# Layer-1 attention: context parts transposed by DMA from SBUF to SBUF, where the matrix engine transposed them through PSUM

## The edit

The four fills and their copies are gone from the three engines. In their place the DMA queue of SyncE, which so far only loaded the context here, issues two transposing transfers a batch, one for each part: it waits until GpSimd has written the whole part, then moves the 128 x 1536 fp16 tile (384 KB) as twelve 128 x 128 blocks into `T_hi` or `T_lo`. The first maximum of a batch waits for the high transfer, the first score product for the low one. The rows of the split context grow from 98 to 128 columns, padded with zeros, set once at the start. Two of the four weight buffers `P`, of which the loop used two, are dropped. The two fills' places in the rotation of the shared banks go too. In layer 0's statistics, two semaphores are merged into their neighbours. All 32 batches are issued unrolled by the queue.

```diff
-    FILL_AT = (2, 4, 10, 13)
-    FILL_EVAC = (4, 7, 12, 16)
-    FILL_DVE = (0, 2)
+    TW = 128
...
-        nat_hi = [carve(J * NATW // 2, fp16, KP).rearrange("p (j c) -> p j c", j=J) for _ in range(2)]
-        nat_lo = [carve(J * NATW // 2, fp16, KP).rearrange("p (j c) -> p j c", j=J) for _ in range(2)]
+        wide_hi = [carve(J * TW // 2, fp16) for _ in range(2)]
+        wide_lo = [carve(J * TW // 2, fp16) for _ in range(2)]
+        nat_hi, nat_lo = ([t[0:KP, :].rearrange("p (j c) -> p j c", j=J) for t in w] for w in (wide_hi, wide_lo))
...
-            return P[u % 4][:, :] if u in POOL_AT else ps[0:KP, SCORE[u % 4], 0:HQ]
+            return P[u // 2 % 2][:, :] if u in POOL_AT else ps[0:KP, SCORE[u % 4], 0:HQ]
...
-            if u in FILL_AT:
-                shared.append(("fill", FILL_AT.index(u), 1))
...
             eng.wait_ge(s["natA_lo"], NB)
+            def turn_c(b, k):
+                eng.wait_ge(s["natC_hi"], 2 * b + 2)
+                eng.dma_start_transpose(T_hi[k], wide_hi[k]).then_inc(s_turnH[k], 16)
+                eng.wait_ge(s["natC_lo"], 2 * b + 2)
+                eng.dma_start_transpose(T_lo[k], wide_lo[k]).then_inc(s_turnL[k], 16)
+
             load_c(0, 0)
             load_c(1, 1)
-            with eng.Fori(1, NB // 2) as i:
-                for k in range(2):
-                    load_c(2 * i + k, k)
+            eng.wait_ge(s["ploA"], 2 * NB)
+            for b in range(NB):
+                turn_c(b, b % 2)
+                if b + 2 < NB:
+                    load_c(b + 2, b % 2)
...
+            for t in wide_hi + wide_lo:
+                eng.memset(t, 0.0).then_inc(s["const"], 1)
+            eng.wait_ge(s["const"], n + 6)
...
-            def fill_evac_c(q, k, bank):
-                T = T_hi if q < 2 else T_lo
-                src = bank16(bank, fp16)[0:C1, 0:6 * 128].rearrange("p (j k) -> p j k", j=6)
-                eng.activation(T[k][0:C1, 6 * (q % 2):6 * (q % 2) + 6, 0:KP], src[:, :, 0:KP], ACT.Copy)\
-                   .then_inc(s["fevC"], 1)
...
-                eng.tensor_tensor(v3[:, 0, :, :], st[:, :, :, 1], st[:, :, :, 4], ALU.subtract).then_inc(s["smd"], 2)
-                eng.tensor_tensor(v3[:, 1, :, :], st[:, :, :, 2], st[:, :, :, 5], ALU.add).then_inc(s["smq"], 2)
-                eng.wait_ge(s["smd"], b + 1)
+                eng.tensor_tensor(v3[:, 0, :, :], st[:, :, :, 1], st[:, :, :, 4], ALU.subtract).then_inc(s["smq"], 1)
+                eng.tensor_tensor(v3[:, 1, :, :], st[:, :, :, 2], st[:, :, :, 5], ALU.add).then_inc(s["smq"], 1)
+                eng.wait_ge(s["smq"], b + 1)
...
-                    if u in FILL_EVAC and not last and FILL_EVAC.index(u) in FILL_DVE:
-                        q = FILL_EVAC.index(u)
-                        eng.wait_ge(s["fillC"], 4 * (b + 1) + q + 1)
-                        src = bank16(shared_bank("fill", q, 1 - k), fp16)[0:C1, 0:6 * 128].rearrange("p (j k) -> p j k", j=6)
-                        eng.tensor_copy((T_hi if q < 2 else T_lo)[1 - k][0:C1, 6 * (q % 2):6 * (q % 2) + 6, 0:KP],
-                                        src[:, :, 0:KP]).then_inc(s["fevC"], 1)
...
-            def fill_c(b, q, k, bank=None):
-                eng.wait_ge(s["natC_hi" if q < 2 else "natC_lo"], 2 * b + q % 2 + 1)
-                if bank is None:
-                    bank = shared_bank("fill", q, k)
-                    bank_free(eng, "fill", q, b)
-                src, dst = (nat_hi if q < 2 else nat_lo)[k], bank16(bank, fp16)
-                for i in range(6):
-                    mm = eng.transpose(dst[0:C1, 128 * i:128 * i + KP], src[:, 6 * (q % 2) + i, 0:C1],
-                                       idh[0:KP, 0:KP])
-                mm.then_inc(s["fillC"], 1)
-
...
-                if n < 2:
-                    eng.wait_ge(s["fevC"], 4 * b + n + 1)
+                if n == 0:
+                    eng.wait_ge(s_turnH[k], 16 * (b // 2) + 16 if isinstance(b, int) else b * 8 + (16 - 8 * k))
...
-                    eng.wait_ge(s["fevC"], 4 * b + 4)
+                    eng.wait_ge(s_turnL[k], 16 * (b // 2) + 16 if isinstance(b, int) else b * 8 + (16 - 8 * k))
...
-                    if u in FILL_AT and not last:
-                        fill_c(b + 1, FILL_AT.index(u), 1 - k)
```

More of the change, by code:

```diff
@@ L88, in flamingo_two_layer_kernel @@
     ND = UN - len(POOL_AT)
+    assert all(u % 2 for u in POOL_AT)
     NATW = C1 + 1
+    TW = 128
     ctx = ExitStack()
@@ L121, in flamingo_two_layer_kernel @@
         xn = sb("xn", [128, TOK])
-        work = sb("work", [128, 2 * J * C + 4 * (J * NATW // 2) + 4 * (J * 128 // 2) + 4 * HQ + 4 * (HQ // 2)])
+        work = sb("work", [128, 2 * J * C + 4 * (J * TW // 2) + 4 * (J * 128 // 2) + 2 * HQ + 4 * (HQ // 2)])
         def carver(flat, at):
@@ L134, in flamingo_two_layer_kernel @@
         raw = [carve(J * C, rows=KP) for _ in range(2)]
-        nat_hi = [carve(J * NATW // 2, fp16, KP).rearrange("p (j c) -> p j c", j=J) for _ in range(2)]
-        nat_lo = [carve(J * NATW // 2, fp16, KP).rearrange("p (j c) -> p j c", j=J) for _ in range(2)]
+        wide_hi = [carve(J * TW // 2, fp16) for _ in range(2)]
+        wide_lo = [carve(J * TW // 2, fp16) for _ in range(2)]
+        nat_hi, nat_lo = ([t[0:KP, :].rearrange("p (j c) -> p j c", j=J) for t in w] for w in (wide_hi, wide_lo))
         T_hi = [carve(J * 64, fp16).rearrange("p (j k) -> p j k", j=J) for _ in range(2)]
         T_lo = [carve(J * 64, fp16).rearrange("p (j k) -> p j k", j=J) for _ in range(2)]
-        P = [carve(HQ, rows=KP) for _ in range(4)]
+        P = [carve(HQ, rows=KP) for _ in range(2)]
         P_lo = [carve(HQ // 2, fp16, KP) for _ in range(4)]
-        xnn = work[:, 2 * J * C + 4 * (J * NATW // 2) + 4 * J * 64:][:, 0:TOK]
+        xnn = work[:, 2 * J * C + 4 * (J * TW // 2) + 4 * J * 64:][:, 0:TOK]
         qP = xnn
-        ph_a = [t.bitcast(fp16)[:, 0:6 * S] for t in P]
+        ph_a = [P[n // 2].bitcast(fp16)[:, HQ * (n % 2):HQ * (n % 2) + 6 * S] for n in range(4)]
         pl_a = [t[:, 0:6 * S] for t in P_lo]
-        carve = carver(work[:, :], 2 * J * C + 4 * (J * NATW // 2) + 4 * J * 64)
+        carve = carver(work[:, :], 2 * J * C + 4 * (J * TW // 2) + 4 * J * 64)
         xh2 = carve(TOK // 2, bf16)
@@ L271, in flamingo_two_layer_kernel @@
             x1 q0 qT a0 a0hi a0lo
-            stA smd smq sme smv smA rsA rcA x2 natA_hi natA_lo fillA fevA maxA redA negA mtA rowA qkA exhA expA ploA pvA uA
+            stA smq smv smA rsA rcA x2 natA_hi natA_lo fillA fevA maxA redA negA mtA rowA qkA exhA expA ploA pvA uA
             sumD invD sumE invE recE invertB bcB unB oB oTB yB ybB xB xh xl h1 r1 hlo1 h2 r2 hlo2 h3 xB2 xh2 xl2 aq ahi alo zrow
-            natC_hi natC_lo natC_64 fillC fevC maxC redC negC mtC rowC qkC exhC expC ploC plpC pvC uC
+            natC_hi natC_lo natC_64 maxC redC negC mtC rowC qkC exhC expC ploC plpC pvC uC
             sel recD bcD unD yh ydD xD we_hi we_steps xe_hi xe_lo score lg ge gate cT cTs gt up th zg zu cw cws shared moe dn fin tr ev out_done""".split()
@@ L277, in flamingo_two_layer_kernel @@
         s_rawA = [sem(f"s_rawA{n}") for n in range(RING)]
+        s_turnH = [sem(f"s_turnH{n}") for n in range(2)]
+        s_turnL = [sem(f"s_turnL{n}") for n in range(2)]
         s_rawC = [sem(f"s_rawC{n}") for n in range(2)]
@@ L364, in bank_free @@
                 what, m, ahead = shared[i]
-                if isinstance(cycle, int) and cycle == -1 and (what == "fill" or not ahead):
+                if isinstance(cycle, int) and cycle == -1 and not ahead:
                     continue
@@ L371, in bank_free @@
                     eng.wait_ge(s["redC"], MU * owner + m + 1)
-                elif what == "fill":
-                    eng.wait_ge(s["fevC"], 4 * owner + m + 1)
                 else:
@@ L494, in _ @@
             eng.memset(A0_hi[:, TOK:TOK + 128], 0.0).then_inc(s["const"], 1)
-            n += 1 + 1 + 12 + 2
+            n += 1 + 1 + 4 + 12 + 2
             eng.wait_ge(s["const"], n)
@@ L775, in _ @@
                 eng.activation(xh[:, cols_of(g)], xn[:, cols_of(g)], ACT.Copy).then_inc(s["xh"], 1)
-            for q in range(4):
-                eng.wait_ge(s["fillC"], q + 1)
-                fill_evac_c(q, 0, 4 + q)
             def relus(g, bank, tiles, done, sig, scale):
@@ L825, in body_c @@
                         u_evac(b, 0)
-                    if u in FILL_EVAC and not last:
-                        q = FILL_EVAC.index(u)
-                        if q not in FILL_DVE:
-                            eng.wait_ge(s["fillC"], 4 * (b + 1) + q + 1)
-                            fill_evac_c(q, 1 - k, shared_bank("fill", q, 1 - k))
             body_c(0, 0, True, False)
@@ L949, in variances @@
                 eng.wait_ge(s["stA"], J * b + J)
-                eng.tensor_tensor(v3[:, 0, :, :], st[:, :, :, 1], st[:, :, :, 4], ALU.subtract).then_inc(s["smd"], 2)
-                eng.tensor_tensor(v3[:, 1, :, :], st[:, :, :, 2], st[:, :, :, 5], ALU.add).then_inc(s["smq"], 2)
```

(15 more changed lines are left out.)

## The computation

```python
def _L1_xattn_ref(x, context, Wq, Wk, Wv, Wo, bo):
    q = (x @ Wq).reshape(B, Nq, h, dh)
    k = (context @ Wk).reshape(B, Nk, h, dh)
    v = (context @ Wv).reshape(B, Nk, h, dh)
    scores = jnp.einsum('bqhd,bkhd->bhqk', q, k) * scale
    attn = jax.nn.softmax(scores, axis=-1)
    out = jnp.einsum('bhqk,bkhd->bqhd', attn, v).reshape(B, Nq, h * dh)
    return out @ Wo + bo
...
x = x + jnp.tanh(g_xattn[0]) * _L0_xattn_ref(_layernorm(x), ctx_768, ...)
x = x + jnp.tanh(g_ffn[0]) * _L0_ffn_ref(_layernorm(x), ...)
x = x + jnp.tanh(g_xattn[1]) * _L1_xattn_ref(_layernorm(x), ctx_768, ...)
x = x + jnp.tanh(g_ffn[1]) * _L1_ffn_ref(_layernorm(x), ...)
```

## The kernel as it stood

| | |
|---|---|
| time, median of 3 (range) | 1484.99 us (1478.27 to 1485.1) |
| the profiled execution: time, span | 1479.38 us, 1477.7 us |
| matrix engine busy, share of the span | 1341.9 us, 91% |
| VectorE busy | 1245.9 us, 84% |
| ScalarE busy | 1099.4 us, 74% |
| GpSimd busy | 692.9 us, 47% |
| granted TensorE clock, mean | 0.941 |
| layer-1 attention, first to last exponential's start | 409.1 us to 1253.0 us |

### Its profile

The page is one execution under the profiler, slowest core; times in us unless marked ns, Lnnn a source line. Parts: engine busy times, 40 slices in busy tenths (PEclk is TensorE's granted clock), DMA queues, the critical chain, the costliest instruction groups (busy, mean ns, idle before and its releaser), DMA issues.

```text
span 1477.7 us, 31514 instructions
## 1 busy us (share of the span) xinstructions
PE 1341.9 (91%) x8547; PEld 777.6 (53%) x8547; DVE 1245.9 (84%) x2580; ACT 1099.4 (74%) x2248; POOL 692.9 (47%) x559
## 2 busy tenths in 40 slices
PE   5887779999899999999999999999999999996877
PEld 3666667565545555555555555555555554454322
DVE  7999998656979899898998989989899897567885
ACT  4887777455779999999999999999999999001322
POOL 5656564513425555555555555555555554301333
PEclk9888787699989999999999999999999999996999
DMA  9422210100000000000000000000000001000000
GB/s 237 125 80 80 79 47 2 63 1 1 0 1 19 30 16 31 16 18 29 16 31 16 19 28 16 31 16 20 27 16 31 18 0 7 4 0 0 7 6 13
DMA packets 22979, 44.15 MB, mean 30 GB/s; under 512 B 6855, under 2 KB 14606, under 8 KB 22926
## 3 DMA queue, kind: packets, MB, share of 16 engines
q1 hardware_dynamic: 22908, 43.47, 10.3%
q10 hardware_dynamic: 18, 0.00, 0.0%
HBM read 42.09 MB, written 0.92 MB: 29 GB/s over the span
## 4 chain that ended last, share of the span: by engine, by line
PE 59%; DVE 22%; issue 12%; ACT 5%; DVEq 1%; POOL 1%; DMA 0%; ACTq 0%; POOLq 0%
PE ps L1622 8%; DVE mx L1133 7%; PE ps L1645 7%; PE ps L1652 7%; PE ps L1646 7%; PE ps L1653 6%; PE ps L1720 3%; DVE AU L942 3%; DVE mx L971 2%; PE ps L1452 2%; PE ps L1529 1%; ACT work L820 1%; ACT ps L820 1%; PE ps L1793 1%; PE ps L1459 1%
## 5 line engine op out<-in xcount | busy, mean ns | idle before, releaser
L1133 DVE TENSOR_REDUCE mx<-ps 128x1 f32<-128x500 f32 x660 | 441.9, 675 | 63.2 <-PE ps L1622 61.1
L819 ACT ACTIVATE w<-ps 125x448 f16<-125x448 f32 x768 | 433.2, 564 | 73.0 <-PE ps L1646 69.7
L567 POOL TENSOR_TENSOR work<-work,w 125x448 f16<-125x448 f32 x256 | 265.1, 1036 | 373.2 <-ACT work L820 373.2
L1152 DVE SCALAR_TENSOR_TENSOR work<-w,ps 125x448 f16<-125x448 f16 x512 | 310.9, 612 | 8.4 <-ACT ps L820 6.9
L820 ACT ACTIVATE ps<-ps 125x448 f32<-125x448 f32 x512 | 288.8, 564 | 0.0
L1652 PE MATMUL ps<-w,work 125*97 125x448 f16 x768 | 274.6, 358 | 2.2 <-POOL work L567 1.6
L1645 PE MATMUL ps<-AU,work 97*128 (+1 forms) x768 | 272.4, 355 | 0.5 <-DVE AU L1143 0.5
L1646 PE MATMUL ps<-AU,work 97*128 (+1 forms) x768 | 270.2, 352 | 0.0
L1622 PE MATMUL ps<-work,AU 96*128 96x500 f16 x660 | 251.3, 381 | 20.8 <-DVE mx L1133 20.7
L1653 PE MATMUL ps<-work 125*97 125x448 f16 x512 | 180.0, 351 | 0.0
L820 ACT ACTIVATE work<-ps 125x448 f32<-125x448 f32 x256 | 145.6, 569 | 0.0
(11 more groups left out here) (280 smaller groups left out, 2440.1 us busy)
## 6 DMA issues: line engine op xcount, KB each, us to landing
work<-in_ctx_dram SPq DMA_DIRECT2D x32, 562.5 KB
AU<-in_ctx_dram SPq DMA_DIRECT2D x24, 504.0 KB
work<-in_ctx_dram SPq DMA_DIRECT2D x8, 504.0 KB
AU<-in_ctx_dram SPq DMA_DIRECT2D x24, 58.5 KB
AU<-in_x_dram SPq DMA_DIRECT2D x1, 896.0 KB, 6.2
out_dram<-work SPq DMA_DIRECT2D x4, 224.0 KB, 2.5
AU<-in_L_xattn_Wq_dram SPq DMA_DIRECT2D x1, 512.0 KB, 17.6
AU<-in_L_xattn_Wo_dram SPq DMA_DIRECT2D x1, 512.0 KB, 19.5
```

What stands on the lines that cost most here:

```text
L567: eng.tensor_tensor(P_lo[u % 4][:, :], whole_c(u), P_hi[u % 4][:, :], ALU.subtract)\
L819: eng.activation(P_hi[slot][:, :], ps[0:KP, SCORE[u % 4], 0:HQ], ACT.Exp, bias=UP).then_inc(s["exhC"], 1)
L1133: eng.tensor_reduce(mx[:, t, c:c + 1], ps[0:QT, shared_bank("max", n, k), 0:KC], AX.X, ALU.max)\
L1152: eng.scalar_tensor_tensor(P_lo[slot][:, :], P_hi[slot][:, :], -SPLIT, whole_c(u), ALU.mult, ALU.add).then_inc(s["ploC"], 1)
```

## Timing with the edit

Change in run time: -2.8%.

The changed kernel takes 1438.93 us (median of 4 runs, 1434.57 to 1442.85) against 1482.42 us before (4 runs): a ratio of 0.972, 95% interval 0.9683 to 0.9757, or 43.5 us less by the medians. The profiled executions have spans of 1432.8 and 1477.7 us. By the exponentials of layer 1, the attention ran from 409 to 1253 us before and runs from 411 to 1210 us now: 844.4 us became 799.5 us. So the whole gain of the profiled pair, 44.9 us, lies in this loop; the stages ahead of it are 2 us longer, and the one behind is 2 us shorter.

The account below looks back on a forecast made before the run. The prediction took three nearly full engines to bound layer 1's loop: 34 to 40 us gained there, some 3 us in the stage before, less a small part for costlier transposing transfers, gave 1453 us, range 1430 to 1545 us.

Parts of the forecast that it names:

- That time taken from the loop counts, and 34 to 40 us of it: In layer 1's loop, time taken from three nearly full engines counts: 1.1 to 1.3 us over 31 batches, 34 to 40 us.
- The least of three reliefs bounds the gain: In layer 1's loop, the smallest of 1.3 us (matrix engine), 1.6 (ScalarE) and 1.1 (VectorE) a batch bounds the gain.
- VectorE's 1.1 us: In each batch of layer 1's loop, two copies of 0.55 us leave VectorE, 1.1 us.
- The matrix engine's term: In each batch of layer 1's loop, four fills of 0.33 us leave the matrix engine, 1.3 us.
- The high transfer comes in time by 0.8 us: Before a batch's first maximum, 4.2 us remain after the split; the transfer takes about 3.4 us, in time by 0.8.
- 3 us from the first batch's four copies in the stage before: In the feed-forward stage before the loop, the first batch's four copies go away, saving some 3 us.
- The other side: In layer 1's loop, a 6.8 us transfer stands the matrix engine 2.6 us in 31 batches, about 1528 us; chance 0.3.
- Twelve blocks in series: In the transposing transfer, 1309 ns for each 128 x 128 block; twelve in series would be an estimated 15.7 us.

## Afterwards

### Why the prediction was right

The main cause of the 43.5 us: in layer 1's loop the matrix engine was the bound, and it was freed of 1.31 us a batch of transposes and of about 0.6 us of standing at two shared PSUM banks, while the DMA brought 0.41 us of new standing. A batch went from 26.35 to 24.88 us, 1.47 us, 31 times.

The runs give this back in steps. With the transposes put back alone, all behind the batch's first maximum, the kernel took 1473.8 us, 1.12 us a batch more than the changed one. With half of them ahead of that maximum it took 1457.9 us, 0.43 us a batch less, since they fill the time in which the matrix engine waits for the transfer. With the copies on ScalarE and VectorE as well, outside the order of the shared banks, it took 1460.0 us, 0.16 us a batch more; with both in that order again 1480.2 us, another 0.60 us and the time of before. The steps add up to 1.45 of the 1.47 us. The traces of before and after agree: 1.31 us of transposes are gone, and the spaces between the matrix engine's products shrank from 1.63 to 1.48 us a batch.

Point by point:

- **That time taken from the loop counts, and 34 to 40 us of it.** Right in sign and near in size (43.5 us by the medians, 44.9 by the two spans), and the time, 1438.9 us, was near the 1453 forecast. The way to the number was only partly right, and that it came so near is in part luck: the waits left out and the late transfer, below, pulled in opposite directions.
- **The least of three reliefs bounds the gain, since three engines are nearly full.** This step failed. With two copies a batch put back on ScalarE and two on VectorE the kernel took 1441.9 us, 3 us more (8 us by the time of a batch), where VectorE's 1.1 us in 31 batches should have cost 34. High busy shares did not make VectorE and ScalarE bounds: they waited for the matrix engine, and the copies halved these waits (12.5 to 6.7 us and 11.4 to 5.8 us in 200 us). The matrix engine's term alone, 1.3 us, was the right one to take; put back, it showed as 1.12 us.
- **The waits at the shared banks were left out of the sum.** The diff takes four users, the four fills, out of the rotation of two banks. That was worth 0.60 us a batch, 19 us: the difference between both put back outside the rotation (25.73 us a batch) and inside it (26.33 us).
- **The high transfer comes in time by 0.8 us.** Wrong by 1.2 us. The transfer's size was good: 3.66 us against the estimate of 3.4. The date at which it is due was mis-sized: 6 units at the average of 1.09 us gave 6.5 us, but the matrix engine could have started the first maximum 5.8 us after the split's start; in this stretch its units are shorter than the average, which holds a batch's waits. The 0.24 us from the landing to the product's start were left out. So it stands 0.41 us in 30 batches, an estimated 12 us that the change could still have had.
- **3 us from the first batch's four copies in the stage before.** They did not come. These copies had run in time in which ScalarE now waits for the matrix engine. Before, the first activation of the feed-forward after layer norm started at 310.77 us, 0.82 us behind its product (309.95); after the change it starts 0.45 us behind it (310.84), so the copies had held it back by an estimated 0.4 us:

```profile
311.29 2.21 ACT L783 ACTIVATE AU<-ps,sx 128x448 f32<-128x448 f32 x4 [2.24 <-PE ps L1535]
```

  That it starts 0.5 us later all the same may come from the start, where GpSimd zeroes the padded tiles for 5.3 us and its first work on data starts at 11.59 us in place of 10.78; no run tried it.

```profile
2.54 5.32 POOL L495 MEMSET work<- 128x1536 f16 x4
...
11.59 2.59 POOL L524 TENSOR_TENSOR AU<-AU,nhalf 128x14 f32<-128x14 f32 x1 [1.42 <-DVE AU L901]
```

  The other 1.6 us by which the loop starts later come up in the layer norm at 357 to 361 us; their cause stays open.
- **The other side: a transfer of twice the plain time would make it 1528 us.** It did not happen, but its price was too low. With the high part 3.7 us later the kernel took 1610.5 us, 171 us more, where a microsecond of standing for each of lateness, as priced, makes an estimated 1553 us. The 3.67 us a batch of standing came, and 2.2 us more, because the matrix engine then ran 4.9 us at half its clock (granted 0.50).
- **Twelve blocks in series.** The Trainium skill (VectorE: DVE Perf Modes, The three transpose paths) gives 1309 ns for a 128 x 128 block by DMA, an estimated 15.7 us for twelve in series. The trace does not agree with a series: twelve blocks landed 3.66 us after one issue.

What stays open: it was not tried which of the 0.60 us belongs to which fill, nor whether a first maximum a unit later would win back the 0.41 us.

### What to carry to other kernels

Busy shares of over 90% on three engines (98%, 93% and 91% of 650 to 850 us before) don't make three bounds: look which engine's idle time ends at which other engine, and price a change by the one that the others wait for. Count what an operation holds (a place in a rotation of two banks, a spot in a fixed order) beside what it costs; here that was 0.60 us a batch next to 1.31 us. The work moved to the DMA cost this loop only the 0.41 us a batch for which the in-order matrix engine waits for it; the date at which it is due is read from the timeline of the stretch ahead of it, not from an average.

### What the runs showed of the hardware

- A transposing DMA from SBUF to SBUF of 384 KB landed after 3.66 us, about what plain transfers of 224 and 896 KB (2.5 and 6.2 us before; the second took 5.5 us after the change) let expect. Its use of the engines is another thing: the queue's share rose from 10.3% of 1477.7 us to 20.0% of 1432.8 us, 2.1 us of all 16 engines for each of the 64, or 5.3 us a MB, while the context's loads took 2.9 us a MB (6.0% of 200 us for 4.20 MB). The queue's packets rose by 1568 for each transfer, 0.39 MB, so about 250 bytes each. The Trainium skill (Advanced Engine Details and Errata, X-Bar Transpose (TRN2)) says that transposing DMAs are as fast as regular ones; by the landing the trace agrees, by engine time it does not, at 1.9 times. No run here tells the transposing from the short packets as the cause, nor a source in SBUF from one in HBM. The queue before, over the span and from 650 to 850 us, where it only loads the context:

```profile
q1 hardware_dynamic: 22908, 43.47, 10.3%
...
q1 hardware_dynamic: 946, 4.20, 6.0%
```

- The transposing issue kept SyncE's queue 1.41 to 1.44 us, a plain load of the context 0.76 us.
- A stand of 4.1 us on the matrix engine cost 2.2 us more at the lower clock level; behind stands of 0.41 us the clock did not fall, with a mean of 1.00 granted from 650 to 850 us.
